# First layer's pipeline with norm of x and turned context one item ahead, score maxima together, and masks repeated by the moving operand

**Trace summary.** The page is one execution under the profiler, slowest core; times in us unless marked ns, Lnnn a source line. Parts: engine busy times, 40 slices in busy tenths (PEclk is TensorE's granted clock), DMA queues, the critical chain, the costliest instruction groups (busy, mean ns, idle before and its releaser), DMA issues. The chain is left out here.

```text
span 896.3 us, 15745 instructions
## 1 busy us (share of the span) xinstructions
PE 703.9 (79%) x5320; PEld 565.0 (63%) x5321; DVE 524.5 (59%) x1165; ACT 305.8 (34%) x520; POOL 259.4 (29%) x276
## 2 busy tenths in 40 slices
PE   0234888888888888889328999999894789999996
PEld 0123666676767666667217888888773667777764
DVE  0446668786868676643376744444642477777652
ACT  1112263726272726344031222222111344444431
POOL 2023032423232323121165600003524544444210
PEclk9996698979796988895659999999995799999998
DMA  3880000000004000000049501006600011111000
GB/s 83 288 272 12 24 14 13 25 12 23 12 23 152 12 0 12 1 14 7 12 117 300 208 30 35 23 23 203 212 14 29 24 28 38 40 36 36 24 12 23
DMA packets 50818, 55.23 MB, mean 62 GB/s; under 512 B 19264, under 2 KB 46816, under 8 KB 48992
## 3 DMA queue, kind: packets, MB, share of 16 engines
q1 hardware_dynamic: 43584, 31.70, 11.6%
q0 software_dynamic: 7200, 23.07, 7.7%
HBM read 39.30 MB, written 15.47 MB: 61 GB/s over the span
## 5 line engine op out<-in xcount | busy, mean ns | idle before, releaser
L791 DVE TENSOR_REDUCE qs<-ps_att 128x4 fp32r<-128x1024 f32 (+1 forms) x48 | 57.5, 1223 | 37.9 <-PE ps_att L993 37.1
L1487 PE MATMUL eps<-high_w,ehT_high 128*128 x152 | 63.6, 418 | 15.0 <-DVE ehT_low L1427 10.9
L1435 DVE TENSOR_TENSOR act_rows<-act_rows,eps 128x512 f32<-128x512 f32 x38 | 26.1, 688 | 77.6 <-PE eps L1489 61.0
L1489 PE MATMUL eps<-high_w,ehT_low 128*128 x152 | 62.2, 409 | 0.0
L1488 PE MATMUL eps<-low_w,ehT_high 128*128 x152 | 61.9, 407 | 0.0
L898 PE MATMUL ps_att<-identr,qs 128*128 128x128 f32 x256 | 34.0, 293 | 24.3 <-DVE yT L800 15.2
L566 ACT ACTIVATE probs<-ps_att 128x1024 f32<-128x1024 f32 x48 | 47.6, 1021 | 15.5 <-PE ps_att L1016 14.9
L1248 POOL TENSOR_TENSOR low_w<-raw_w,high_w 128x1024 fp32r<-128x1024 f32 x18 | 42.7, 2403 | 31.7 <-DMA raw_w<-in_L_ffn_expert_wv 17.4
L898 PEld LDWEIGHTS ps_att<-identr,qs 128*128 128x128 f32 x256 | 30.6, 167 | 29.6 <-DVE qs L791 11.3
L1356 ACT ACTIVATE act_rows<-eps 128x512 f32<-128x512 f32 x38 | 22.8, 599 | 73.0 <-PE eps L1489 72.9
L434 POOL TENSOR_TENSOR qk<-rope_a,rope_b 128x512 f32<-128x512 f32 x16 | 21.2, 1326 | 85.5 <-DVE rope_b L781 85.5
(11 more groups left out here) (321 smaller groups left out, 1990.0 us busy)
## 6 DMA issues: line engine op xcount, KB each, us to landing
slots<-zeros SPq DMA_DIRECT2D x1, 8576.0 KB, 32.6
high_w<-in_L_ffn_expert_wv POOLq DMA_DIRECT2D x6, 1024.0 KB, 9.4
raw_w<-in_L_ffn_expert_wv POOLq DMA_DIRECT2D x6, 1024.0 KB, 13.6
high_w<-in_L_ffn_expert_proj POOLq DMA_DIRECT2D x3, 1024.0 KB, 7.3
raw_w<-in_L_ffn_expert_proj POOLq DMA_DIRECT2D x3, 1024.0 KB, 9.3
rows<-slots SPq DMA_DIRECT2D x19, 128.0 KB, 2.1
slots<-out_rows SPq DMA_DIRECT2D x19, 128.0 KB, 1.7
ctx_in<-in_ctx SPq DMA_DIRECT2D x8, 256.0 KB, 2.7
```

Source lines behind the costliest of these rows:

```text
L791: nc.vector.tensor_reduce(minus, ps_att[half][:, :, :].rearrange("p b (i k) -> p b i k", k=w), AX.X, ALU.max, negate=True).then_inc(s_max[ ...
L1487: nc.tensor.matmul(to, hT_high[lane][:, cc, :], high_w[:, these], start=cc == 0, stop=False)
L1489: last = nc.tensor.matmul(to, hT_low[lane][:, cc, :], high_w[:, these], start=False, stop=cc == CC - 1)
```

**Old kernel.**

| what | value |
|---|---|
| time, median of 3 | 898.28 us |
| profiled execution's own time, and its span | 898.25 us, 896.3 us |
| TensorE busy, matmuls / weight loads | 703.9 us (79%) / 565.0 us |
| VectorE, ScalarE, GpSimd busy | 524.5, 305.8, 259.4 us |
| stretch 186 to 250 us (64 us): TensorE, VectorE, ScalarE, GpSimd busy | 54.39, 49.45, 28.12, 17.75 us |
| the same stretch: granted TensorE clock | 0.79 of full speed |
| stretch 315 to 380 us (65 us): TensorE, VectorE busy; clock | 54.31, 46.09 us; 0.84 |
| mask matmuls for the scores (L988) | 256, 25.8 us busy, 242 ns mean |

**Reference program.**

```
x = x + tanh(g_xattn[0]) * channel_attention(layernorm(x), ctx, ctx)   # 4 heads of 64, softmax over channels
h = layernorm(x)                                                      # then the block's own layernorms
  h  = causal_conv3(layernorm(h) * ln1)                               # depthwise, 3 taps
  q, k, v = split(h @ attn_w)                                         # 16 heads of 16, rotary on q and k
  p  = softmax(where(causal, q @ k.T / 4, -1e30))
  h2 = h + (p @ v) @ proj_w
  out = h2 + chosen expert of 4 (layernorm(h2) * ln2)                 # argmax of h @ router_w
x = x + tanh(g_ffn[0]) * out
```

**Modification.** The schedule gets a fifth stage `n`, one item ahead of `a`: the norm of x (statistics, power, norm) and the turned context of the next item stand there, late in the period, and the pipeline has one more period at the fill. The rest of the channel mixer stands early in its period on TensorE, VectorE and ScalarE. On VectorE the residual and its statistics of the attention's output come ahead of all score maxima; on TensorE the first scores of both halves stand together and are followed by qkv 0 and qkv 1. The masks of all pairs in a bank are added by one matmul whose moving operand repeats the mask, instead of one for each pair; the identity is the stationary operand, as before. `first_tap` is the second half of `conv_input` under its own name.

```diff
--- before.py
+++ after.py
@@ -288,15 +288,19 @@
 
         def pipeline(eng, period, between):
 
-            period(0, None, None, None)
+
+
+            period(0, None, None, None, None)
+            period(1, 0, None, None, None)
             between()
-            period(1, 0, None, None)
-            period(2, 1, 0, None)
-            with eng.Fori(0, B - 3) as it:
-                period(it + 3, it + 2, it + 1, it)
-            period(None, B - 1, B - 2, B - 3)
-            period(None, None, B - 1, B - 2)
-            period(None, None, None, B - 1)
+            period(2, 1, 0, None, None)
+            period(3, 2, 1, 0, None)
+            with eng.Fori(0, B - 4) as it:
+                period(it + 4, it + 3, it + 2, it + 1, it)
+            period(None, B - 1, B - 2, B - 3, B - 4)
+            period(None, None, B - 1, B - 2, B - 3)
+            period(None, None, None, B - 1, B - 2)
+            period(None, None, None, None, B - 1)
 
         @block.sync
         def _(sp):
@@ -462,16 +466,16 @@
                 pool.wait_ge(scattered, 16 * CH * s + 16 * CH)
                 pool.sem_inc(rows_left, 1)
 
-            def period(a, r, s, e):
-
-                work(a, x_power)
+            def period(n, a, r, s, e):
+
                 work(r, first_norm)
                 work(e, x2_power)
                 work(r, rope_add, 0)
                 work(a, bias_share)
                 work(r, rope_add, 1)
+                work(a, x1_power)
+                work(n, x_power)
                 work(r, low_parts, 0)
-                work(a, x1_power)
                 work(r, low_parts, 1)
                 work(e, scatter)
                 work(e, left)
@@ -521,6 +525,8 @@
                                                 ACT.Identity, scale=ln1[:, 0, cc:cc + 1], bias=ln1[:, 1, cc:cc + 1])
                 last.then_inc(hT_done, 1)
 
+            def first_tap(s):
+
                 act.wait_ge(hT_done, done(s))
                 act.wait_ge(qkv_ps, free(s, 3))
                 for cc in range(CC):
@@ -590,29 +596,30 @@
                                                 scale=g["ln2"][:, 0, cc:cc + 1], bias=g["ln2"][:, 1, cc:cc + 1])
                 last.then_inc(h2T_done, 1)
 
-            def period(a, r, s, e):
+            def period(n, a, r, s, e):
 
                 work(r, conv_input)
                 work(s, queries_turned, 0)
+                work(r, first_tap)
                 work(s, queries_turned, 1)
-                work(a, ctx_turned)
                 work(s, keys_turned, 0)
+                work(a, channel_exp)
                 work(s, keys_turned, 1)
-                work(a, x_norm)
                 work(e, x2_norm)
                 work(e, u2_turned)
                 work(s, peaks_turned, 0)
-                work(a, channel_exp)
                 work(s, peaks_turned, 1)
                 work(s, probs_exp, 0, 0)
                 work(s, probs_exp, 1, 0)
                 work(s, probs_exp, 0, 1)
+                work(a, mix_turned)
                 work(s, probs_exp, 1, 1)
-                work(a, mix_turned)
                 work(s, probs_exp, 0, 2)
                 work(s, probs_exp, 1, 2)
                 work(r, high_parts, 0)
                 work(r, high_parts, 1)
+                work(n, ctx_turned)
+                work(n, x_norm)
                 work(r, values)
 
             def weights_high():
@@ -852,29 +859,29 @@
                 nc.vector.tensor_tensor(g["next"][:, :], g["next"][:, :], ps_end[:, 2 * T - E0:2 * T], ALU.add).then_inc(route, 1)
                 dve.wait_ge(route, done(s, ROUTE_STEPS, 9))
 
-            def period(a, r, s, e):
-
-                work(a, x_stats)
+            def period(n, a, r, s, e):
+
+                work(a, channel_sums)
+                work(a, channel_peaks)
                 work(r, conv_taps)
+                work(e, residual2)
+                work(e, x2_stats)
                 work(s, peaks, 0, 0)
                 work(s, peaks, 1, 0)
-                work(e, residual2)
-                work(e, x2_stats)
                 work(s, peaks, 0, 1)
                 work(s, peaks, 1, 1)
-                work(a, channel_sums)
                 work(s, peaks, 0, 2)
                 work(s, peaks, 1, 2)
-                work(a, channel_peaks)
                 work(r, rotate, 0)
                 work(a, channel_softmax)
-                work(r, rotate, 1)
                 work(a, channel_mix)
                 work(e, choice)
+                work(r, rotate, 1)
+                work(a, shift_split)
                 work(e, residual3)
-                work(a, shift_split)
                 work(a, residual1)
                 work(a, x1_stats)
+                work(n, x_stats)
                 work(e, slots)
                 work(a, x1_norm)
                 work(s, normalise, 0)
@@ -984,9 +991,8 @@
                 ch, w = (0, P) if n == 0 else (1, T)
                 pairs = range(HP) if n == 0 else range(2 * n - 2, 2 * n)
                 for par in range(2):
-                    for j, i in enumerate(pairs):
-                        nc.tensor.matmul(ps_att[half][:, par, j * w + w - P:(j + 1) * w], identb, maskb, start=j == 0, stop=False,
-                                         skip_group_check=True)
+                    nc.tensor.matmul(ps_att[half][:, par, :].rearrange("p (j n) -> p j n", n=w)[:, :, w - P:w], identb,
+                                     maskb.unsqueeze(1).to_broadcast([P, len(pairs), P]), start=True, stop=False, skip_group_check=True)
                 for j, i in enumerate(pairs):
                     for par in range(2):
                         r = slice(par * SLOT, par * SLOT + PARTS)
@@ -1007,9 +1013,8 @@
                 kc, q0, w = (1, P, P) if n == 2 else (0, 0, T)
                 pairs = range(HP) if n == 2 else range(2 * n, 2 * n + 2)
                 for par in range(2):
-                    for j, i in enumerate(pairs):
-                        nc.tensor.matmul(ps_att[half][:, par, j * w:j * w + P], identb, maskTb, start=j == 0, stop=False,
-                                         skip_group_check=True)
+                    nc.tensor.matmul(ps_att[half][:, par, :].rearrange("p (j n) -> p j n", n=w)[:, :, 0:P], identb,
+                                     maskTb.unsqueeze(1).to_broadcast([P, len(pairs), P]), start=True, stop=False, skip_group_check=True)
                 for j, i in enumerate(pairs):
                     for par in range(2):
                         r = slice(par * SLOT, (par + 1) * SLOT)
@@ -1078,31 +1083,30 @@
             pe.wait_ge(prepared, 1)
             pe.wait_ge(pads, 1)
 
-            def period(a, r, s, e):
+            def period(n, a, r, s, e):
 
                 work(r, turn_x1)
                 work(s, turn_queries, 0)
-                work(a, turn_ctx)
+                work(a, channel_scores)
                 work(s, turn_queries, 1)
                 work(s, turn_keys, 0)
+                work(e, project)
                 work(s, turn_keys, 1)
-                work(e, project)
                 work(s, scores, 0, 0)
+                work(s, scores, 1, 0)
                 work(r, qkv, 0)
-                work(s, scores, 1, 0)
+                work(r, qkv, 1)
                 work(s, scores, 0, 1)
-                work(a, channel_scores)
                 work(s, scores, 1, 1)
+                work(e, turn_u2)
                 work(s, scores, 0, 2)
                 work(s, scores, 1, 2)
-                work(e, turn_u2)
+                work(e, router)
                 work(s, turn_peaks, 0)
-                work(r, qkv, 1)
-                work(e, router)
                 work(s, turn_peaks, 1)
-                work(r, qkv, 2)
                 work(s, scores_T, 0, 0)
                 work(s, scores_T, 1, 0)
+                work(r, qkv, 2)
                 work(s, scores_T, 0, 1)
                 work(s, scores_T, 1, 1)
                 work(a, turn_mix)
@@ -1111,6 +1115,7 @@
                 work(e, rank)
                 work(a, channel_out)
                 work(s, outputs, 0)
+                work(n, turn_ctx)
                 work(s, outputs, 1)
 
             def weights_there():
```

**Forecast.** TensorE was taken to bound the period by its work, remaining waits and granted clock. Full periods gave 29 us, the two last 3 us each, together 35; less 7 for the fill, net 28: 870 us, range 850 to 893.

**Outcome.** New time over old: 0.9714, so faster.

The change makes the kernel faster: 869.34 us (864.6 to 872.49, 4 runs) against 897.01 us (887.95 to 901.12, 4 runs), a ratio of 0.9714 with a 95% interval of 0.9651 to 0.9777. The medians are 27.7 us apart.

A forecast was written before the change was run, and what follows sets the result against it.

The forecast's parts named there:

- The total: Whole kernel: 35 us won less 7 us charged for the fill, a net of 28 us, giving 870 us.
- The masks: TensorE, mask matmuls before the scores: wide ones need fewer starts and loads, 0.1 us less per group, about 1.3 us a period.
- The waits: TensorE's two waits for the score maxima, 2.04 and 1.02 us: reordering VectorE and qkv takes 2 us off the two.
- The clock: TensorE's granted clock, falling around the first wait for the maxima: a steadier clock gives 1.5 us back a period.
- 4.8 us a period, 29 us over six: First layer's loop: masks, waits and clock sum to about 4.8 us a period, 29 us over six full periods.
- 3 us in each of the two last periods: The two last periods with scores, which have no new item: 3 us won in each.
- 7 us lost in the fill: Fill: item 0's turn_x1 comes behind the wait for item 1's context; up to 8.2 us become serial, 7 charged once.
- The way to the other side: VectorE: later conv_taps and first maximum bring new waits of 2 us or more beyond the gain every period; about 920 us.

**Why the prediction was right in its sum, and which of its steps missed.**

The main cause: the new order of the score maxima and the earlier norm and channel mixer, only both together, shorten the six periods with qkv and scores from 261.95 to 236.61 us, 43.7 to 39.4 us on average, because TensorE waits less and works at a higher granted clock. That it takes both is shown by having each alone:

| | norm and mixer as before | norm one item ahead, mixer early |
|---|---|---|
| maxima as before | 893.9 us (kernel before) | 902.4 us |
| maxima together | 885.0 us | 866.1 us (small masks); 869.3 us (the whole change, timed apart, beside 897.0 us before) |

The small masks are one mask matmul for each pair of heads again. With the earlier mixer alone and with the new order alone a full period, one with all stages in work, lasted 44.4 us, just as before. The order alone moves the wait from the maxima, 2.04 and 1.02 us, to the mixer's results: the rotary step for the last qkv waits 1.35 us and the turned mix 1.90, since VectorE does the channel sums behind the maxima. The earlier mixer alone leaves a wait of 2.47 us for the maxima and brings one of 1.85 us for the convolution. Added up from each alone, +8.5 and -8.9 us, the change would have been worth nothing. Taken over the six periods of each profiled execution, TensorE's time was (the last row is the change with the split of the qkv weights moved ahead in the fill):

| kernel | six periods | busy | idle | clock |
|---|---|---|---|---|
| before | 261.95 | 225.16 | 36.79 | 0.84 |
| earlier norm and mixer alone | 259.02 | 215.92 | 43.10 | 0.88 |
| new order alone | 261.04 | 229.92 | 31.12 | 0.85 |
| both, small masks | 238.82 | 217.61 | 21.21 | 0.88 |
| both (the change) | 236.61 | 213.04 | 23.57 | 0.91 |
| both, weight split early in the fill | 234.09 | 210.14 | 23.95 | 0.92 |

The idle time is where the two parts help each other: 43.1 and 31.1 us with one of them, 21.2 to 24.0 with both. The busy time falls with the earlier mixer alone (225.2 to 215.9 us) and not with the order alone (229.9), and was 210 to 218 us in the three kernels with both; so by these executions, one of each kernel, the higher clock came with the mixer. Which piece of the first part is needed, the norm one item ahead, the turned context or the mixer's early place, no run separates.

- **The total, 870 us and a net of 28 us.** Right in size: 869.34 us, 27.7 us between the medians. It came out of terms that erred in both directions.
- **The masks, 1.3 us a period for fewer starts and loads (twelve groups at 0.1 us are 1.2).** Missed: they are worth nothing that shows. Eight small masks delay the score matmuls by 0.56 us and two wide ones by 0.54, and with the small masks put back the kernel took 866.1 us. At equal clock the period was the same (39.08 and 39.14 us). The time went with the columns: 0.54 to 0.56 us for 1024 of them and 0.32 to 0.33 for 512, in small matmuls or wide ones, and the weight loads lay under other work. The Trainium skill, "TensorE: Matmul & The Clock Gate", section "Wait — 56ns, not 53.3ns?", gives back-to-back matmuls their columns at 2.4 GHz and 2.5 ns each; by that, as an estimate, six starts less are 15 ns. The trace agrees, with 0.02 us.
- **The waits, 2 us off the two for the maxima.** Right in size: 3.06 us became 0.76. Against it stand new small waits, 0.58 us for the convolution, 0.43 for the turned peaks and 0.87 instead of 0.36 for the probabilities, so that all idle time of TensorE fell by 1.68 us in the one period read closely (44.38 us before, 39.14 after), and by 2.2 us a period over six. The reason given, that VectorE does the residual and its statistics between the maxima, holds for the wait of 2.04 us alone. Before that of 1.02 us it does the channel sums, as its timeline in the kernel before shows:

```profile
234.06 0.15 DVE L681 COPY x_sum<-ps_ch 128x2 f32<-128x2 f32 x1
...
236.44 2.36 DVE L791 TENSOR_REDUCE qs<-ps_att 128x4 fp32r<-128x1024 f32 x2
```

The prediction had no term for the place of these sums. The change puts them ahead of all maxima; put behind all maxima, with the new order alone, they made the rotary step and the mix late, by 1.35 and 1.90 us of TensorE's time.
- **The clock, 1.5 us given back.** The right mechanism, and too low: in the period read busy time fell by 3.56 us (38.26 to 34.70) at a granted clock of 0.96 instead of 0.85, over six periods by 2.0 us each, and as the masks are worth nothing, this is the clock. Two neighbouring periods of the kernel with the weight split early bear out the price: 40.56 us at 0.92 and 37.70 at 1.00, with the same idle time. The levels are seen in the qkv matmuls of 512 columns of the kernel before, which start 0.43 us apart in the low stretch and 0.23 to 0.24 in the other (239.33 to 239.76 and 226.30 to 226.53), the 1.2 and 2.4 GHz levels. The Trainium skill, the same page, section "A second HAM failure mode: psum-queue depth-cycling", tells of a clock that falls because TensorE idles for short times between groups of matmuls. The trace agrees as far as it goes: in the period before no wait was longer than 2.04 us, and the clock was low behind it.
- **4.8 us a period, 29 us over six.** Near: 5.24 us in the period read, but 4.2 us on average and 25.3 us over six. The masks' 1.3 us were missing, and waits and clock together brought 0.7 us more than their 3.5. The reason given was incomplete: the prediction credited the order of the maxima and the masks and saw the stage ahead only as a cost in the fill. The runs show that the order wins nothing in a full period without it.
- **3 us in each of the two last periods.** Too low by half: 12.25 us in both. With the order alone they were 10.4 us shorter (79.56 to 69.20 us); with no mixer in the period the order needs nothing else. Between executions they vary: in the three kernels with both parts they took 67.3 to 72.3 us. In the change the clock rose there too, from 0.83 to 0.95 in the first of the two.
- **7 us lost in the fill.** Right in size, 7.89 us, and wrong in its cause for the most part. The wait for item 1's context was named; what came behind it was not. The split of the qkv weights into high and low parts by ScalarE and GpSimd stands behind the whole period, which now contains the turned context and the norm of item 1. The timelines of ScalarE and then of GpSimd in the fill show it, in the kernel before:

```profile
42.44 1.47 ACT L620 CAST qkv_high<-qkv_w 128x1536 fp32r<-128x1536 f32 x1
```

```profile
49.20 3.41 POOL L482 TENSOR_TENSOR qkv_low<-qkv_w,qkv_high 128x1536 fp32r<-128x1536 f32 x1
```

and in the kernel after:

```profile
63.77 1.46 ACT L627 CAST qkv_high<-qkv_w 128x1536 fp32r<-128x1536 f32 x1
```

```profile
65.37 3.42 POOL L486 TENSOR_TENSOR qkv_low<-qkv_w,qkv_high 128x1536 fp32r<-128x1536 f32 x1 [15.07 <-ACT qkv_high L627]
```

Before, the split was done ahead of the start of item 0's turned x at 53.34 us. Now TensorE waits 6.63 us for it. With the split moved ahead of item 1's work the first period with scores began 4.9 us earlier; the other 3.0 us stayed, and that the wait for the context costs them is only argued.
- **The way to the other side, new waits from the later convolution.** It did not come: the wait for the convolution is 0.58 us. With the order around the maxima put back it was real, 1.85 us in the period read.

What stays open is what exactly makes the clock fall. In the periods of 44.4 us (in the kernel before and the two with one part alone) it was 0.85 to 0.88 on average, and low behind waits of 1.85 to 2.47 us. But waits of 1.35 us (for the rotary step, with the new order alone) and 1.38 us (for the attention's output yT, in the kernel after) were not followed by a fall, while in the kernel after one came behind a wait of 0.43 us. No run changed the clock with the waits held fixed.

**What to carry to other kernels.**

When several engines take fixed lists of steps, moving one step gives its place in the list to another one: read for every reordering what now stands behind what on each engine, since two moves that add up to nothing when each is made alone (here the earlier norm and mixer, +8.5 us, and the score maxima together, -8.9 us) can be worth 28 us together. A short wait of TensorE costs more than its length when the clock is low behind it, so compare busy time at equal work before and after, not idle time alone. When a pipeline gets a stage ahead, look at what is done once between its first periods: here the weight split came to stand behind a DMA's landing, which cost 4.9 us.

**What the runs showed of the hardware.**

Small matmuls with the same stationary operand cost no more than wide ones: eight of 128 columns delay what follows by 0.56 us and two of 512 by 0.54, although TensorE's weight loads were busy for 27.11 us in a period with the small masks and for 24.77 with the wide ones, at the same clock of 0.96: the loads that went had lain under other work. And one program, that with the weight split early in the fill, ran equal periods at different clocks: 40.56 us at 0.92 and 37.70 us at 1.00 right behind it. Its idle time was the same in both, 4.44 and 4.46 us, so the 2.9 us were not waits, and the work was the same.
